# The normalised input h: from TensorE's transposes to VectorE's squares and a trip through HBM

## The edit

For the first six graphs h goes the old way. For the others ScalarE makes h, with its ReLU, by one activation (scale rstd, bias -mean * rstd, which GpSimd computes); VectorE transposes it in squares of 32 x 32; SyncE's queue writes it to an HBM buffer in four DMAs and reads it back in one; ScalarE rounds it from SBUF into h_hi, and GpSimd in place of VectorE makes h_lo. The uses of PSUM by the transposes leave the rotation, so a pair of steps has 12 uses of the four banks instead of 14. The statistics run one step earlier.

```diff
-EVEN_USES = ["h_t", "qk0", "o", "qk1", "qk2", "v"]
-ODD_USES = ["av0", "av1", "h_t", "qk0", "o", "qk1", "qk2", "v"]
+EVEN_USES = ["qk0", "o", "qk1", "qk2", "v"]
+ODD_USES = ["av0", "av1", "qk0", "o", "qk1", "qk2", "v"]
+H_BY_PE = 6
...
     SyncE, def step(s):
+                if there(s + 6):
+                    put_h_aside(s + 6)
+                if there(s + 5) and s + 5 >= H_BY_PE:
+                    fetch_h(s + 5)
                 if there(s + 3):
                     load_adj(s + 3)
+                if there(s - 1):
+                    put_aside(s - 1)
                 if there(s - 5):
                     store(s - 5)
                 if there(s + 10):
                     load_x(s + 10)
-                if there(s - 1):
-                    put_aside(s - 1)
+            def put_h_aside(graph):
+                n = h_place(graph, ASIDE_RING)
+                sp.wait_ge(s_h_turned, graph - H_BY_PE + 1)
...
+                places = h_aside[n].rearrange("(j a) (i f) -> i a j f", j=squares, i=squares)
+                for i in range(squares):
+                    sp.dma_start(places[i], h_turned[i * SQUARE:(i + 1) * SQUARE, h_place(graph, 2), :, :, :
+                                                     ].rearrange("a j t n -> a j (t n)")).then_inc(s_h_aside[n], DMA)
+            def fetch_h(graph):
+                n = h_place(graph, ASIDE_RING)
+                sp.wait_ge(s_h_aside[n], squares * h_landed(graph, ASIDE_RING))
...
+                sp.dma_start(h_moved[:, h_place(graph, 2), :, :, :].rearrange("p i t n -> p (i t n)"),
+                             h_aside[n]).then_inc(s_h_moved[h_place(graph, 2)], DMA)
...
     GpSimd, def step(s):
                 if there(s - 1):
                     normalise(s - 1)
-                if there(s + 6):
-                    scale_of_h(s + 6)
-                if there(s + 5):
-                    make_h(s + 5)
-                if there(s + 6):
-                    root_of_h(s + 6)
+                if there(s + 7):
+                    scale_of_h(s + 7)
+                    root_of_h(s + 7)
+                if there(s + 4) and s + 4 >= H_BY_PE:
+                    rest_of_h(s + 4)
                 if there(s - 2):
                     add_bo(s - 2)
+                if there(s + 7):
+                    shift_of_h(s + 7)
                 if there(s + 1):
                     bias_v(s + 1)
+            def rest_of_h(graph):
+                pool.wait_ge(s_h_hi, graph + 1)
+                nc.gpsimd.tensor_tensor(h_part_squares(h_lo, graph), moved_squares(graph),
+                                        h_part_squares(h_hi, graph).bitcast(F32), ALU.subtract).then_inc(s_h_rest, 1)
...
     TensorE, def step(s):
-                if there(s + 4):
-                    transpose_h(s)
+                if s + 4 < H_BY_PE:
+                    transpose_h(s + 4)
...
     ScalarE, def step(s):
                 if there(s - 1):
                     exponentials(s - 1, (11,))
+                if s >= 0 and there(s + 6):
+                    make_h(s + 6)
...
+            def make_h(graph):
+                place = graph % RING
+                act.wait_ge(s_small, 4 * graph + 4)
...
+                nc.scalar.activation(h_rows[:, graph % H_RING, :], x_in[:, graph % X_RING, :], ACT.Relu,
+                                     scale=rstd[:, place, :], bias=shift[:, place, :]).then_inc(s_h, 1)
...
     VectorE, def step(s):
                 if there(s - 1):
                     invert(s - 1)
-                if there(s + 7):
-                    statistics(s + 7)
+                if there(s + 8):
+                    statistics(s + 8)
                 if there(s - 1):
                     factors(s - 1)
-                if there(s + 7):
-                    mean(s + 7)
+                if there(s + 8):
+                    mean(s + 8)
+                if there(s + 6) and s >= 0:
+                    turn_h(s + 6)
                 if s % 2 and there(s - 5):
                     rest_of_o(s - 5)
                     rest_of_o(s - 4)
                 if there(s):
                     for j in range(quads):
                         bias_scores(s, j)
-                if there(s + 4):
-                    rest_of_h(s)
+                if 0 <= s and s + 4 < H_BY_PE:
+                    rest_of_h(s + 4)
                 if there(s - 1):
                     turn_squares(s - 1)
...
+            def turn_h(graph):
+                dve.wait_ge(s_h, graph + 1)
...
+                nc.vector.transpose(
+                    h_turned[:, h_place(graph, 2), :, :, :].rearrange("p j t n -> p t j n"),
+                    h_rows[:, graph % H_RING, :].rearrange("p (t j n) -> p t j n", t=tiles, j=squares)
+                    ).then_inc(s_h_turned, 1)
```

More of the change, by code:

```diff
@@ L17 @@
 X_RING = 12
+H_RING = 4
 V_RING = 8
@@ L26 @@
 BANKS = 4
-EVEN_USES = ["h_t", "qk0", "o", "qk1", "qk2", "v"]
-ODD_USES = ["av0", "av1", "h_t", "qk0", "o", "qk1", "qk2", "v"]
+EVEN_USES = ["qk0", "o", "qk1", "qk2", "v"]
+ODD_USES = ["av0", "av1", "qk0", "o", "qk1", "qk2", "v"]
 USES = [(0, name) for name in EVEN_USES] + [(1, name) for name in ODD_USES]
-AHEAD = {"av0": -5, "av1": -4, "h_t": 4, "o": -5, "v": 2}
+AHEAD = {"av0": -5, "av1": -4, "o": -5, "v": 2}
+H_BY_PE = 6
 BY_PE = 3
@@ L42 @@
 TURN, SCORE = "turn", "score"
-TILE_BANKS = {3: ((TURN, 2), (TURN, 0), (TURN, 0)), 2: ((SCORE, 0), (SCORE, 1), (SCORE, 2)),
+TILE_BANKS = {3: ((TURN, 0), (TURN, 2), (TURN, 2)), 2: ((SCORE, 0), (SCORE, 1), (SCORE, 2)),
               1: ((SCORE, 0), (SCORE, 1), (SCORE, 2))}
-AV_BANKS = {6: (TURN, 3), 5: (TURN, 1), 4: (SCORE, 3), 3: (TURN, 3), 2: (TURN, 1)}
-LAST_AV_BANKS = ((TURN, 3), (TURN, 2), (SCORE, 0))
-O_BANKS = {7: (TURN, 0), 6: (TURN, 2), 5: (TURN, 1), 4: (TURN, 2), 3: (TURN, 0), 2: (SCORE, 3), 1: (TURN, 0)}
+AV_BANKS = {6: (TURN, 1), 5: (TURN, 3), 4: (SCORE, 3), 3: (TURN, 1), 2: (TURN, 3)}
+LAST_AV_BANKS = ((TURN, 1), (TURN, 0), (SCORE, 0))
+O_BANKS = {7: (TURN, 2), 6: (TURN, 0), 5: (TURN, 3), 4: (TURN, 0), 3: (TURN, 2), 2: (SCORE, 3), 1: (TURN, 2)}
 EXP_ORDER = [t * 4 + j for half in (0, 2) for t in range(3) for j in (half, half + 1)]
@@ L107, in attention_layer @@
         rstd = sb("rstd", [RING, 1])
-        h_rows = sb("h_rows", [2, width])
+        shift = sb("shift", [RING, 1])
+        h_rows = sb("h_rows", [H_RING, width])
+        h_turned = sb("h_turned", [2, squares, tiles, SQUARE])
+        h_moved = sb("h_moved", [2, squares, tiles, SQUARE])
         h_hi = sb("h_hi", [2, tiles, PAIR, nodes], F32R)
@@ L131, in attention_layer @@
                  for n in range(ASIDE_RING)]
+        h_aside = [nc.dram_tensor(f"h_aside{n}", [128, width], F32, kind="Internal").ap()
+                   for n in range(ASIDE_RING)]
         ps_scores = [ctx.enter_context(nc.psum_tensor(f"ps_scores{j}", [128, 512], F32))
@@ L144, in attention_layer @@
         s_moved = [sem(f"s_moved{s}") for s in range(2)]
+        s_h_aside = [sem(f"s_h_aside{s}") for s in range(ASIDE_RING)]
+        s_h_moved = [sem(f"s_h_moved{s}") for s in range(2)]
         s_fetched_last = sem("s_fetched_last")
@@ L154, in attention_layer @@
         s_h_t = sem("s_h_t")
+        s_h_turned = sem("s_h_turned")
+        s_h_rest = sem("s_h_rest")
         s_qk = sem("s_qk")
@@ L192, in in_bank @@
         def in_bank(step, name):
-            if step < 0 and name == "h_t":
-                return ps_scores[step % quads]
             return ps_turn[turn(step, name) % BANKS]
@@ L220, in channels, with h_bank, h_landed, h_place @@
             return slice(c * 128, (c + 1) * 128) if n in "qk" else slice(0, width)
+        def h_bank(graph):
+            return ps_scores[graph] if graph < 4 else in_bank(graph - 4, "o")
+        def h_landed(graph, ring):
+            return DMA * ((graph - H_BY_PE) // ring + 1)
+        def h_place(graph, ring):
+            return (graph - H_BY_PE) % ring
+        def wait_for_h_lo(eng, graph):
+            if graph < H_BY_PE:
+                eng.wait_ge(s_h_lo, graph + 1)
+            else:
+                eng.wait_ge(s_h_rest, graph - H_BY_PE + 1)
+        def h_part(part, graph):
+            return part[:, graph // PAIR % 2, :, graph % PAIR, :]
+        def h_part_squares(part, graph):
+            return h_part(part, graph).rearrange("p t (i n) -> p t i n", i=squares)
+        def moved_squares(graph):
+            return h_moved[:, h_place(graph, 2), :, :, :].rearrange("p i t n -> p t i n")
         def av_bank(graph):
@@ L267, in step @@
                     load_x(s + 10)
-                if there(s - 1):
-                    put_aside(s - 1)
+            def put_h_aside(graph):
+                n = h_place(graph, ASIDE_RING)
+                sp.wait_ge(s_h_turned, graph - H_BY_PE + 1)
+                if graph - ASIDE_RING >= H_BY_PE:
+                    sp.wait_ge(s_h_moved[h_place(graph - ASIDE_RING, 2)], h_landed(graph - ASIDE_RING, 2))
+                places = h_aside[n].rearrange("(j a) (i f) -> i a j f", j=squares, i=squares)
```

(117 more changed lines are left out.)

## The computation

```python
h = jnp.maximum(_layernorm(x, axis=-1), 0.0)
q = (h @ Wq.T).reshape(B, N, NUM_HEADS, HEAD)
k = (h @ Wk.T).reshape(B, N, NUM_HEADS, HEAD)
v = (h @ Wv.T + bv).reshape(B, N, NUM_HEADS, HEAD)
a = jnp.einsum('bnhd,bmhd->bhnm', q, k) * SCALE + adj[:, None, :, :]
a = softmax(a)                      # a row that is all zero gives zeros
o = jnp.einsum('bhnm,bmhd->bnhd', a, v).reshape(B, N, HIDDEN)
out = x + o @ Wo.T + bo
```

## Baseline

| | before |
|---|---|
| median of 3 runs | 1115.52 us (1113.96 to 1116.38) |
| profiled execution, its own time | 1114.65 us |
| its span, first to last instruction | 1112.8 us |
| TensorE clock granted | 1.000 |
| TensorE (PE) busy | 1089.6 us, 98% |
| weight loads (PEld) busy | 1023.4 us, 92% |
| VectorE (DVE) busy | 1055.8 us, 95% |
| ScalarE (ACT) busy | 886.4 us, 80% |
| GpSimd (POOL) busy | 826.5 us, 74% |
| DMA: bytes moved, packets | 260.56 MB, 147379 |
| DMA share of 16 engines, 300 to 600 us | 77% |

### Its profile

One profiled execution on the slowest core, in us unless ns is written; L12 is line 12 of the kernel. 1 busy time (PEld: TensorE's weight loads), 2 busy tenths in 40 slices (PEclk: granted clock), 3 DMA queues, 4 the chain that ended last, 5 costly groups with the idle time before them and its releaser, 6 DMA issues.

```text
span 1112.8 us, 37846 instructions
## 1 busy us (share of the span) xinstructions
PE 1089.6 (98%) x12324; PEld 1023.4 (92%) x12324; DVE 1055.8 (95%) x4235; ACT 886.4 (80%) x3858; POOL 826.5 (74%) x1159
## 2 busy tenths in 40 slices
PE   6799999999999999999999999999999999999997
PEld 5789999999999999999999999999999999999996
DVE  5899999999999999999999999999999999999986
ACT  4888888887887887888788788788888878878875
POOL 5677777877877877877877777777778778778753
DMA  6377787787787777777877877877877877877763
GB/s 189 108 233 236 231 266 233 233 269 224 242 263 221 253 252 228 257 248 226 261 240 231 264 230 234 264 232 232 269 226 237 264 228 244 261 229 241 238 200 132
DMA packets 147379, 260.56 MB, mean 234 GB/s; under 512 B 16240, under 2 KB 131184, under 8 KB 147184
## 3 DMA queue, kind: packets, MB, share of 16 engines
q1 hardware_dynamic: 129328, 160.62, 45.0%
q10 hardware_dynamic: 17856, 97.53, 28.5%
HBM read 134.61 MB, written 123.47 MB: 232 GB/s over the span
## 4 chain that ended last, share of the span: by engine, by line
PE 93%; ACT 3%; DVE 2%; issue 1%; POOL 1%; DMA 0%; ACTq 0%; POOLq 0%
PE ps_turn L440 70%; PE ps_scores L491 10%; PE ps_turn L501 8%; PE ps_turn L453 5%; ACT probs L703 2%; DVE scores L861 1%; ACT qk_t L676 0%; POOL h_rows L329 0%; PE ps_scores L532 0%; DMA x_in<-in_x 0%; PE ps_turn L609 0%; PE ps_scores L453 0%; PE ps_scores L440 0%; POOL rstd L322 0%; DVE probs L923 0%
## 5 line engine op out<-in xcount | busy, mean ns | idle before, releaser
L703 ACT ACTIVATE probs<-scores,minus_max 128x128 f32<-128x128 f32 x1536 | 597.8, 394 | 108.0 <-DVE minus_max L861 108.0
L345 POOL TENSOR_TENSOR probs<-probs,factor 128x512 f32<-128x512 f32 x381 | 385.9, 1041 | 263.0 <-DVE factor L894 263.0
L861 DVE CUSTOM_DVE_ANT_0 scores<-ps_scores,adj_in 128x128 f32<-128x128 f32 x1536 | 334.5, 286 | 3.5 <-PE ps_scores L491 2.9
L703 ACT ACTIVATION_READ_ACCUMULATOR probs<-scores,minus_max 128x1 f32 x1536 | 295.1, 192 | 0.0
L879 DVE STREAM_TRANSPOSE turned<-probs 128x1536 f32<-128x1536 f32 x125 | 221.8, 1774 | 0.4 <-POOL probs L345 0.4
L870 DVE TENSOR_REDUCE max_abs<-scores 128x12 f32<-128x1536 f32 x128 | 221.7, 1732 | 0.0
L440 PE MATMUL ps_turn<-h_hi,w_k_hi 128*128 128x256 f32 x576 | 167.5, 291 | 4.8 <-DVE h_lo L848 3.2
L440 PE MATMUL ps_turn<-h_hi,w_q_hi 128*128 128x256 f32 x576 | 167.2, 290 | 4.7 <-DVE h_lo L848 4.7
L440 PE MATMUL ps_turn<-h_hi,w_q_lo 128*128 128x256 f32 x576 | 162.5, 282 | 0.0
L440 PE MATMUL ps_turn<-h_lo,w_q_hi 128*128 128x256 f32 x576 | 162.3, 282 | 0.0
L440 PE MATMUL ps_turn<-h_lo,w_k_hi 128*128 128x256 f32 x576 | 161.8, 281 | 0.0
(11 more groups left out here) (84 smaller groups left out, 2370.0 us busy)
## 6 DMA issues: line engine op xcount, KB each, us to landing
aside<-turned SPq DMA_DIRECT2D x500, 192.0 KB, 4.9
attn_t<-aside ACTq DMA_DIRECT2D x124, 768.0 KB, 5.8
x_in<-in_x SPq DMA_DIRECT2D x128, 192.0 KB, 6.5
out_rows_dram<-out_rows SPq DMA_DIRECT2D x128, 192.0 KB, 4.3
adj_in<-in_adj SPq DMA_DIRECT2D x128, 64.0 KB, 5.2
attn_t<-aside SPq DMA_DIRECT2D x1, 768.0 KB, 5.4
w_q<-in_L_gnn_Wq SPq DMA_DIRECT2D x1, 576.0 KB, 5.3
w_k<-in_L_gnn_Wk SPq DMA_DIRECT2D x1, 576.0 KB, 6.5
```

What stands on the lines that cost most here:

```text
L345: nc.gpsimd.tensor_tensor(probs[:, b, of, :], probs[:, b, of, :], factor[:, b, of].unsqueeze(2).to_broadcast([128, quads, nodes]), ALU.mul ...
L703: last = nc.scalar.activation(probs[:, b, h, :], scores[:, b, h // quads, h % quads, :], ACT.Exp, scale=-1.0, bias=minus_max[:, b, h // qu ...
L861: last = nc.vector.tensor_tensor_reduce(out=scores[:, graph % 2, t, j, :], in0=ps_scores[j][:, t * nodes:(t + 1) * nodes], in1=adj_in[:, p ...
```

## Measured

The kernel now needs 4.0% more time.

| | before | after |
|---|---|---|
| median | 1115.95 us (1113.96 to 1116.9, 4 runs) | 1160.70 us (1156.06 to 1161.61, 4 runs) |
| ratio | | 1.0396, 95% interval 1.0381 to 1.041 |
| profiled execution, its own time | 1114.65 us | 1160.67 us |
| its span | 1112.8 us | 1158.8 us |

The kernel is slower by 44.8 us. From the page of the kernel after come the span, the busy times, and the chain of work that ended last, by engine.

What follows compares the result with a forecast made beforehand. It took a closed VectorE-ScalarE loop to bound the step: 0.45 us for the transpose less 0.09 us of filled wait, x 122 graphs = 44 us on 1115.5 us; predicted 1160 us, 8 times in 10 between 1143 and 1182 us.

Steps and rivals of the forecast that it cites:

- the loop, and not TensorE, holds the step: Steady state: a closed loop between VectorE and ScalarE, reciprocal to next reciprocal, is all path, 7.85 us in an even step.
- the transpose stands inside the loop and the pass that it replaces stood outside: VectorE: the new transpose comes after the mean and before the scores, 0.45 us; the rest-of-h pass stood behind the score passes.
- The forecast pass: VectorE's transpose of h, 384 elements per partition: 0.45 us, a quarter and a little of 1.774 us for 1536.
- ScalarE's own new pass ends in time and costs nothing: ScalarE: its new pass ends before VectorE asks for it, and ScalarE waits for VectorE there anyway.
- the moves of h through HBM cost nothing: HBM moves of h: they start a step ahead of use and the longer step makes room; nothing counted.
- the term for odd steps: VectorE, odd steps: the new 0.45 us transpose fills the wait for o_hi, 0.09 us per graph over all graphs.
- The sum: Whole kernel: (0.45 - 0.09) us x 122 graphs = 44 us, on 1115.5 us.
- The strongest way to the other side: TensorE sets the pace, not the loop; 0.27 us x 122 = 33 us would go, 1083 us; faster by over 0.2%: 0.10.

## Looking back

### Why the prediction was right in its size and wrong in three of its steps

The main cause of the loss is that the change puts work into a closed loop between VectorE and ScalarE, and that this loop had only 0.29 us in two steps to spare. The loop is: reciprocal, VectorE's passes ahead of the scores, six score passes, twelve exponentials, reciprocal. Before the change TensorE set the pace of a pair of steps: its attention product started every 16.84 us, 59 times in a row. The loop alone needs 7.85 (even) + 8.70 (odd) = 16.55 us, as a kernel without the trip of h through HBM and with both new passes out of the loop showed. After the change the two steps take 8.25 + 9.21 = 17.46 us, and TensorE waits. The loop grew by 0.91 us, and the pair, over TensorE's 16.84 us, by 0.62 us, hence 37.8 us in 122 steps. With the trip left out, moving VectorE's transpose of h behind the score passes brought the even steps back to 7.85 us and the time from 1150.91 to 1127.26 us; moving ScalarE's new pass as well brought the odd ones to 8.70 us and the time to 1104.49 us.

- **That the loop, and not TensorE, holds the step: half right.** An even step of 7.85 us is a lap of the loop: wherever the transpose was moved out, the undisturbed even steps took 7.85 us again, with less work on TensorE. But before the change the pair was TensorE's. Where an even step took 8.11 us, the odd one behind it took 8.73 instead of 8.99, as ScalarE then waited less for the attention product. So 0.29 us of new work per pair was free. The forecast took off only VectorE's wait for ScalarE's rounding of the attention output, 0.09 us per graph or 0.18 us per pair. That TensorE held the pair is read from the trace; no run changed TensorE's work alone.
- **That the transpose stands inside the loop and the pass that it replaces stood outside: right.** VectorE's busy time hardly changed (1055.8 to 1052.9 us), only its place did. The forecast pass was 0.45 us; it took 0.56 us, with 0.49 us from its start to the next pass, and lengthened the even step by 0.40 us. The Trainium skill, "VectorE: DVE Perf Modes", section on the TRN2 errata, gives (N + 151) / 0.96 ns for an fp32 tensor_tensor; carried over to a transpose of 384, as an estimate, that is 557 ns, and the trace agrees with 560 ns.
- **That ScalarE's own new pass ends in time and costs nothing: wrong.** It takes 703 ns and stands ahead of ScalarE's two passes that round the attention output (o_hi); in odd steps VectorE's two rest-of-o passes, which stand ahead of the scores, wait for those. Without VectorE's transpose in the loop the odd step was still 9.21 us; with ScalarE's pass moved to the idle time before the exponentials it was 8.70 us. So this pass alone adds 0.51 us to the loop's odd step; against the kernel before, where TensorE's pace already held 0.29 us of it, 0.22 us shows. In the changed kernel VectorE's transpose runs beside it; what the transpose alone would do to an odd step was not run (0.49 us more by its place, as an estimate). In the sum, the term for odd steps (0.45 - 0.18 = 0.27 us) came out near the measured 0.22 us by luck: half of its cause was missing, and what was free was larger.
- **That the moves of h through HBM cost nothing: wrong.** The DMA share from 300 to 600 us rose from 77 to 92%, some reads of h landed after 6 us and more instead of 3.4 us, and ScalarE stood waiting with the exponentials behind it. Without the trip the kernel took 1150.91 us, so this term is 9.8 us. It hangs on when the trip begins: with the transpose behind the score passes, the kernel with the trip took 1162.07 us and without it 1127.26 us, 34.8 us less.
- **The sum.** Forecast was 0.36 us x 122 = 44 us. Measured were 37.8 us from the loop and 9.8 us from late h, and the last steps, where h is no longer made, ran 1.9 us shorter than before. The forecast 1160 us met 1160.70 us by luck, because a loop term that was 6 us too large and a trip term that was 10 us too small almost cancelled.
- **The strongest way to the other side, TensorE setting the pace: right about the kernel before, wrong in what follows.** It had 33 us to gain. But the loop stood 0.29 us per pair behind TensorE, so no more than 61 x 0.29 = 17.7 us was open, as an estimate, and the change put 0.91 us per pair into the loop. With the new work out of the loop the kernel took 1104.49 us, 11 us under the kernel before: ScalarE's wait for the attention product in odd steps is gone (8.99 to 8.70 us), less some longer odd steps. This kernel has no trip of h, so 1104.49 us is what the loops allow, not what a whole kernel reaches. With the trip in and only VectorE's transpose moved it took 1162.07 us, as h then starts later and arrives late more often. A kernel with both passes moved and the trip kept was not run.

### What to carry to other kernels

Before work is moved off the fullest engine, look for a loop of waits between other engines: take one operation that waits, follow what releases it around to the same operation a step later, and add up the durations. Then compare the lap with the pace of the fullest engine over the same steps, which is the time from one start of an operation of its own to the next. The difference is all that relief can give, and all that new work in the loop can take for nothing; here it was 0.29 us of 16.84. An engine that sets the pace can be told by its starts: TensorE's kept their distance here while the steps of the others varied and made up for each other. Once the loop is the longer one, a pass costs its length in it even on an engine with idle time; so when a pass moves, ask first where in the order of its engine it lands and who stands behind it. A pass that replaces another of equal length is not free if the old one stood behind the release and the new one stands in front of it.

### What the runs showed of the hardware that was not expected

- One activation from SBUF over 384 elements took 703 ns where its scale and bias are columns in SBUF, and 525 ns where they are constants (h_hi). The Trainium skill, "ScalarE: Activation LUTs", section "What ACT_TABLE_LOAD costs", gives 186 ns + 0.833 ns per element with constants, and about 93 ns more for each operand that is a column: 506 and 692 ns as estimates. The trace agrees to 19 ns.
- SyncE's queue took 18.1% more of the 16 DMA engines between 300 and 600 us (45.2 to 63.3%, 869 us of engine time) for 12.1 MB more (43.86 to 55.97 MB): by difference 13.9 GB/s per engine, against 43.86 MB in 2170 us, 20.2 GB/s, before. The added write goes out in pieces of 384 bytes (three tiles of 32 f32). The Trainium skill, "DMA: Bandwidth & Descriptors", section on the specifications, puts the smallest transfer at line rate at 512 bytes; these rates agree, though no run here changed the size of the pieces alone, and the engines were fuller as well (77 to 92%).
